# Graph attention: the mean over the nodes from one matmul for four batches, spread over the partitions by a DMA

### Which function is being tuned?

```python
feat_proj = (feats @ fc_w + fc_b).reshape(bs, n, HEADS, dim).transpose(0, 2, 1, 3)
q = feat_proj @ q_w + q_b
k = feat_proj @ k_w + k_b
logits = q + jnp.swapaxes(k, -1, -2)
masked = logits + (1.0 - adj_mat[:, None]) * NEG
masked = jax.nn.leaky_relu(masked, negative_slope=0.01)
attn = jax.nn.softmax(masked, axis=-1)
out = attn @ feat_proj
out = out.transpose(0, 2, 1, 3).reshape(bs, n, HEADS * dim)
out = out @ fp_w + fp_b + feats
gnn = jax.nn.sigmoid(out)
x = _layernorm(x + gnn, axis=-1)
```

### What was edited?

TensorE now does one matmul for a group, with the four columns of `x_sum` as stationary operand, so that the result has four partitions (one row of 128 for each batch). ScalarE copies these rows to `mean_rows` with the factor 1/N. GpSimd's queue stores them to `mean_dram` and, when the store has landed, loads them back, broadcast to 128 partitions, into `mean_out`. For batch 0, `add_mean` moves from after head 6 to after head 7. The wait of TensorE in `bias` is now for `mean_rows`, and that of `add_mean` is for the broadcast DMA.

```diff
--- before.py
+++ after.py
@@ -82,6 +82,7 @@
         cols = [sb(f"cols{n}", [P, NC, P]) for n in range(2)]
         x_sum = [sb(f"x_sum{n}", [P, GROUP]) for n in range(2)]
         x_copy = sb("x_copy", [P, N])
+        mean_rows = [sb(f"mean_rows{n}", [GROUP, D]) for n in range(2)]
         mean_out = [sb(f"mean_out{n}", [P, GROUP, D]) for n in range(2)]
 
 
@@ -106,6 +107,7 @@
         result = [sb(f"result{n}", [P, NC, D]) for n in range(2)]
 
         first_dram = nc.dram_tensor("first_dram", [H, N], F32, kind="Internal").ap()
+        mean_dram = nc.dram_tensor("mean_dram", [2, GROUP, D], F32, kind="Internal").ap()
         rows_dram = nc.dram_tensor("rows_dram", [2, P, N], F32, kind="Internal").ap()
 
         ps_head = [pb(f"ps_head{n}", [P, 2, 512]) for n in range(2)]
@@ -148,7 +150,9 @@
         s_xsum = sem("x_sum_ready")
         s_C_ps = sem("first_C_spread_in_psum")
         s_mean_ps = sem("mean_out_in_psum")
-        s_mean = sem("mean_out_ready")
+        s_mean_rows = sem("mean_rows_ready")
+        s_mean_st = sem("mean_rows_stored")
+        s_mean = [sem(f"mean_out_broadcast{n}") for n in range(2)]
 
         s_proj_ps = sem("proj_in_psum")
         s_proj_a = sem("proj_copied_by_scalar")
@@ -187,7 +191,7 @@
         STEPS = H + 1
 
         def mean_after(b):
-            return 6 if b == 0 else 5
+            return H - 1 if b == 0 else 5
 
         def acc_steps(b, h):
 
@@ -286,6 +290,18 @@
                 pool.tensor_tensor(x_const[b % 2][:], x_in[b % 3][:], out_const[:].unsqueeze(1).broadcast_to([P, NC, D]),
                                    ALU.add).then_inc(s_xconst, 1)
 
+            def spread_mean(group):
+                pool.wait_ge(s_mean_rows, group + 1)
+                if group > 1:
+                    pool.wait_ge(s_mean[group % 2], 16 * (group // 2))
+                pool.dma_start(mean_dram[group % 2], mean_rows[group % 2][:]).then_inc(s_mean_st, 16)
+                pool.wait_ge(s_mean_st, 16 * (group + 1))
+                if group > 1:
+                    pool.wait_ge(s_acc, STEPS * GROUP * (group - 1))
+                flat = mean_dram[group % 2].unsqueeze(0).rearrange("a b d -> a (b d)")
+                pool.dma_start(mean_out[group % 2][:].rearrange("p b d -> p (b d)"),
+                               flat.broadcast_to([P, GROUP * D])).then_inc(s_mean[group % 2], 16)
+
             pool.wait_ge(s_small, 16)
             load_adj(0)
             pool.wait_ge(s_v[0], 1)
@@ -311,6 +327,10 @@
                     if b > 1:
                         pool.wait_ge(s_res, b - 1)
                     pool.tensor_tensor(rstd[:], var_eps[:], minus_half, ALU.pow).then_inc(s_rstd, 1)
+                if b == 0:
+                    spread_mean(0)
+                if b % GROUP == 2 and b // GROUP + 1 < GROUPS:
+                    spread_mean(b // GROUP + 1)
             for half in range(2):
                 chunks = slice(2 * half, 2 * half + 2)
                 pool.wait_ge(s_var_h, half + 1)
@@ -357,9 +377,9 @@
             def copy_mean(group):
                 act.wait_ge(s_mean_ps, group + 1)
                 if group > 1:
-                    act.wait_ge(s_acc, STEPS * GROUP * (group - 1))
-                act.activation(mean_out[group % 2][:], ps_misc[:].rearrange("p (b d) -> p b d", b=GROUP), ACT.Copy,
-                               scale=1.0 / N).then_inc(s_mean, 1)
+                    act.wait_ge(s_mean_st, 16 * (group - 1))
+                act.activation(mean_rows[group % 2][:], ps_misc[0:GROUP, 0:D], ACT.Copy,
+                               scale=1.0 / N).then_inc(s_mean_rows, 1)
 
             def copy_proj(b, u):
                 half, jc = u // NC, u % NC
@@ -520,7 +540,7 @@
                     pe.wait_ge(s_mats, 16)
                     pe.wait_ge(s_w, EARLY * NC)
                 else:
-                    pe.wait_ge(s_mean, group)
+                    pe.wait_ge(s_mean_rows, group)
                 pe.matmul(ps_misc[:, 0:1], pick_max, row_max[1][:], start=True, stop=True).then_inc(s_bias_ps, 1)
 
             def first_columns():
@@ -542,10 +562,8 @@
                     pe.wait_ge(s_vsum, 3)
                 pe.wait_ge(s_cols, group + 2)
                 pe.wait_ge(s_xsum, GROUP * (group + 1))
-                for n in range(GROUP):
-                    m = pe.matmul(ps_misc[:, n * D:(n + 1) * D], x_sum[group % 2][:, n:n + 1].broadcast_to([P, P]),
-                                  v_sum[:], start=True, stop=True)
-                m.then_inc(s_mean_ps, 1)
+                pe.matmul(ps_misc[0:GROUP, 0:D], x_sum[group % 2][:], v_sum[:], start=True,
+                          stop=True).then_inc(s_mean_ps, 1)
 
             def proj(b, u):
                 half, jc = u // NC, u % NC
@@ -764,7 +782,7 @@
 
             def add_mean(b):
                 dve.wait_ge(s_acc, acc_steps(b, mean_after(b)))
-                dve.wait_ge(s_mean, b // GROUP + 1)
+                dve.wait_ge(s_mean[(b // GROUP) % 2], 16 * (b // GROUP // 2 + 1))
                 for ic in range(NC):
                     n = dve.scalar_tensor_tensor(out=acc[b % 2][:, ic, :], in0=mean_out[(b // GROUP) % 2][:, b % GROUP, :],
                                                  scalar=empty_row[b % 2][:, ic:ic + 1], in1=acc[b % 2][:, ic, :],
```

### Where does the old version spend its time?

One profiled execution on the slowest core, in us unless ns is written; L12 is line 12 of the kernel. 1 busy time (PEld: TensorE's weight loads), 2 busy tenths in 40 slices (PEclk: granted clock), 3 DMA queues, 4 the chain that ended last, 5 costly groups with the idle time before them and its releaser, 6 DMA issues.

```text
span 604.4 us, 12271 instructions
## 1 busy us (share of the span) xinstructions
PE 594.0 (98%) x4506; PEld 523.0 (87%) x4506; DVE 534.6 (88%) x1203; ACT 329.6 (55%) x1143; POOL 52.8 (9%) x56
## 2 busy tenths in 40 slices
PE   9999999999999999999999999999999999999994
PEld 5778989989898898989889898898989889898994
DVE  2986998989989899898989989899898989989696
ACT  1476356573655637656473655666455563655533
POOL 2200020010202002020010202002020100100001
PEclk8999999999999999999999999999999999999998
DMA  7738034034261412434035241522434042040001
GB/s 212 192 136 283 1 62 162 23 51 142 54 226 37 126 63 57 157 54 157 19 72 191 53 157 34 132 81 36 158 53 158 19 89 107 15 158 1 19 1 36
DMA packets 33613, 57.21 MB, mean 95 GB/s; under 512 B 1545, under 2 KB 26377, under 8 KB 31505
## 3 DMA queue, kind: packets, MB, share of 16 engines
q1 hardware_dynamic: 24672, 47.40, 23.1%
q0 software_dynamic: 8448, 8.39, 9.3%
q10 hardware_dynamic: 432, 0.63, 0.3%
HBM read 59.55 MB, written 5.26 MB: 107 GB/s over the span
## 4 chain that ended last, share of the span: by engine, by line
PE 95%; DVE 2%; ACT 1%; issue 1%; POOL 0%; POOLq 0%; DVEq 0%
PE ps_head L569 74%; PE ps_proj L564 18%; DVE W L732 1%; PE ps_misc L465 1%; PE ps_head L480 1%; PE ps_misc L546 1%; PE ps_rows L507 0%; ACT G L372 0%; PE ps_misc L537 0%; PE ps_proj L472 0%; PE ps_head L486 0%; DVE acc L761 0%; DVE acc L870 0%; DVE acc L769 0%; PE ps_misc L498 0%
## 5 line engine op out<-in xcount | busy, mean ns | idle before, releaser
L569 PEld LDWEIGHTS ps_head<-G,W 128*128 128x128 f32 x4096 | 468.3, 192 | 33.6 <-issue 33.4
L569 PE MATMUL ps_head<-G,W 128*128 128x129 f32 x4096 | 470.4, 275 | 0.0
L732 DVE SCALAR_TENSOR_TENSOR W<-C_bc,cols,adj 128x512 f32<-128x512 f32 x480 | 342.2, 775 | 0.0
L382 ACT ACTIVATE z<-ps_head,row_inv 128x128 f32<-128x128 f32 x508 | 145.2, 369 | 250.9 <-DVE row_inv L750 250.9
L372 ACT ACTIVATE G<-ps_proj,cols 128x128 f32<-128x128 f32 x480 | 131.5, 412 | 0.2 <-PE ps_proj L564 0.2
L564 PE MATMUL ps_proj<-V,xT 128*128 128x512 f32 x256 | 121.1, 594 | 0.0
L761 DVE TENSOR_TENSOR acc<-z,acc 128x512 f32<-128x512 f32 x111 | 75.9, 684 | 0.1
L564 PEld LDWEIGHTS ps_proj<-V,xT 128*128 128x128 f32 x256 | 43.7, 192 | 31.2 <-issue 31.2
L747 DVE TENSOR_SCALAR row_sum<-ps_head 128x4 f32<-128x4 f32 x127 | 20.1, 158 | 43.9 <-PE ps_head L569 43.7
L313 POOL TENSOR_TENSOR rstd<-var_eps,small 128x4 f32<-128x4 f32 x15 | 15.4, 1029 | 494.1 <-DVE var_eps L792 494.1
L750 DVE RECIPROCAL row_inv<-row_sum 128x4 f32<-128x4 f32 x127 | 22.6, 178 | 4.4
(11 more groups left out here) (77 smaller groups left out, 102.2 us busy)
## 6 DMA issues: line engine op xcount, KB each, us to landing
C_bc<-rows_dram SPq DMA_DIRECT2D x15, 1536.0 KB, 8.8
adj<-in_adjT POOLq DMA_DIRECT2D x16, 512.0 KB, 5.8
C_bc<-rows_dram SPq DMA_DIRECT2D x15, 512.0 KB, 5.2
x_in<-in_x SPq DMA_DIRECT2D x16, 256.0 KB, 2.8
out<-result SPq DMA_DIRECT2D x15, 256.0 KB, 2.4
xT<-in_xT SPq DMA_DIRECT2D x3, 1024.0 KB, 11.0
C_bc<-first_dram SPq DMA_DIRECT2D x1, 1024.0 KB, 6.4
rows_dram<-rows SPq DMA_DIRECT2D x4, 256.0 KB
```

The lines of the kernel that those rows point to most:

```text
L382: a = act.activation(z[h % 2][:, ic, :], head_out(h, slice(0, D))[:, ic // 2, ic % 2, :], ACT.Copy, scale=row_inv[h % 2][:, ic:ic + 1])
L569: return pe.matmul(ps_head[n % 2][:, ic // 2, o:o + COLS], W[n % NP][:, jc, ic * P:(ic + 1) * P], G[(n // H) % 2][:, jc, n % H, :], start= ...
L732: dve.scalar_tensor_tensor(out=W[n % NP][:, jc, :], in0=C, scalar=t_cols[:, jc, h:h + 1], in1=adj[b % 3][:, jc, :], op0=ALU.max, op1=ALU.m ...
```

### What were the times without the change?

| what | value |
|---|---|
| time, median of 3 runs | 608.23 us (608.2 to 608.56) |
| the profiled execution's own time | 606.19 us |
| its span | 604.4 us |
| TensorE matmul (PE) busy | 594.0 us, 98% |
| VectorE (DVE) busy | 534.6 us, 88% |
| ScalarE (ACT) busy | 329.6 us, 55% |
| GpSimd (POOL) busy | 52.8 us, 9% |
| mean granted TensorE clock | 0.993 of full speed |

### What was expected?

TensorE was taken to bound the kernel: six records of 0.11 us fewer a group, 2.7 us over four groups, less 0.3 us for the narrow operand, with no new wait reaching TensorE, gave 605.8 us (range 604.9 to 607.4 us).

### What happened to the run time?

New time over old: 0.9968, so close to no change.

The changed kernel takes 605.54 us (median of 18 runs, 603.65 to 607.28); the kernel before, beside it on the same chip, takes 608.18 us (18 runs, 606.16 to 608.68). The ratio is 0.9968, 95% interval 0.9958 to 0.9979.

What follows compares the result with a forecast made beforehand.

Steps and rivals of the forecast that it cites:

- only TensorE's queue counts: Whole kernel: TensorE is busy 98% of the span, so what leaves its queue leaves the time, unless something new makes it wait.
- ScalarE's shorter copy: ScalarE's copy of the mean, 0.61 us, gets shorter; claimed to be worth nothing, as ScalarE idles.
- the sum behind it: Four mean groups on TensorE: 2.7 us saved, less 0.3 us in all for the narrow operand.
- what the forecast called faster: Outcome for the whole kernel: chance of faster 0.82, within 0.2% 0.13, slower 0.05.
- the cost of the narrow operand: Mean matmul on TensorE: going from four stationary columns back to full width may cost a little, 0.3 us in all.
- The step on the new wait: Group 0: broadcast lands at 65 to 67 us; VectorE keeps 1.9 us slack, so waiting 1 or 2 us shouldn't reach TensorE.
- The strongest way to the other side: Group 0's broadcast lands near 72 us, VectorE stands still, TensorE waits some 4 us for z: 609.6 us; slower 0.05.

### Why was the prediction right, and where it was not?

**The main cause, and its size.** The change is faster because it takes three of four mean matmuls out of TensorE's queue, which bounds the kernel (98% busy, 95% of the chain that ended last). Each of the four groups gained 0.37 to 0.40 us where nothing else came between. With the four matmuls put back and the store and the broadcast kept, the gain was gone (a stretch of the run with one group's mean in it took 144.56 us, against 144.55 us before the change and 144.18 us after it). From the last attention matmul ahead of the mean to the first behind the next projection TensorE took 2.72 us before and 2.34 us after, 0.38 us less, which is the whole gain of such a stretch. So the forecast that only TensorE's queue counts, and that ScalarE's shorter copy (0.25 us in place of 0.61 us) is worth nothing, was right.

**The time.** The forecast was 605.8 us (604.9 to 607.4 us); the median was 605.54 us. But the sum behind it said 2.4 us of gain, and the change itself brings 1.2 us in the profiled executions behind the first 30 us, and 1.3 to 1.5 us between runs in the same band of times. Some 1.2 us of the 2.64 us between the medians is the luck of the starts. The first 12 us of an execution can take up to 2 us more or less, and the times fall into bands about 2 us apart (606.5 and 608.4 us before, 605.1 and 606.9 us after). Two executions with the same work behind the start (574.5 us) show it: they took 606.19 and 608.12 us, and one was already 1.95 us behind the other 30 us in. That every run's band comes from its start is not shown. Of 18 runs each, 12 of before and 6 of the changed kernel were in the late band. In a second set of runs the changed kernel had 8 of 12 there and the one before 17 of 35, and the medians were 0.43 us apart. So the forecast time came out nearly right by luck: two misses, told below, were made up for by the starts. The real gain is 0.2% of the time, at the edge of what the forecast called faster.

**The step that failed most: the cost of the narrow operand.** The forecast took 0.11 us for each record, six records less a group, and 0.3 us off over all four groups for the operand of four columns. The records themselves were sized right: with an operand padded to 128 columns, a group gained 0.67 us, which is six times 0.11 us. With four columns it gained 0.38 us, so that the narrow form costs 0.29 us a group, some 1.2 us in all, nearly four times what was taken off. The weight loads show how: the four-column load started at 53.19 us with its own matmul, not 0.11 us ahead, and the next full load started 0.31 us later, only with its own matmul. At full width the loads started at 51.94 and 52.16 us, each 0.11 us ahead of its matmul. The trace of before held a sign of it: its 32-column load of `w_rows` started at 66.35 us with its own matmul, and the head's load behind it at 67.35 us with its own. The Trainium skill, "TensorE: Matmul & The Clock Gate", Part 3, "The mechanism", says that weight loads overlap with running matmuls only when the row group differs, but also that a load into the background weight buffer is pulled ahead. Here the full-width loads overlapped on the same 128 rows, and the narrow one, also on 128 rows, did not, so the row group does not explain the difference; the measurement decides. Why the narrow load does not run ahead stays open.

**The step on the new wait: VectorE's slack.** The forecast had the broadcast land in time, and it did: it was issued at 62.97 us, landed 3.7 us later and was used at 68.79 us. It looked for the danger in that landing, and gave VectorE a slack of 3.0 us to the matmuls that want z (ScalarE's scaled head result), of which the moved addition would leave 1.9 us. There it missed. At the place that it named TensorE did not wait, but the slack was about 1.55 us, since the tightest place is some 16 us later, where the projection waits for ScalarE's copies of `G`, which stand behind z in its queue. And a second lateness came in that the forecast had not seen. GpSimd waited 33.1 us for the mean rows with its later work behind the wait, so its `x_const` addition slid from 54.8 us, where it did VectorE no harm that counted, to 64.3 us, beside VectorE's weights. Four weights took 3.48 us in place of 2.71 us, and one of the four had all of the difference (1.49 us, the others some 0.74 us). The 0.77 us and the moved 1.14 us of additions made VectorE 1.90 us late and TensorE lost 0.36 us, once.

Two runs show that the moved addition needs the collision beside it to cost anything. Moved alone, it cost nothing (VectorE 1.12 us late). With GpSimd's store and broadcast put behind its `x_const` addition, and the moved addition kept, the weights took 2.71 us, VectorE was 1.13 us late, and the stretch of the run that holds the wait took 144.17 us in place of 144.52 us. With four mean matmuls put back the collision was longer (3.79 us for four weights), VectorE was 2.21 us late, and TensorE lost 0.65 us. 1.90 less 0.36 and 2.21 less 0.65 are both about 1.55 us, the slack. No run had the collision without the moved addition; that its 0.77 us alone would stay within the slack is inferred. The Trainium skill, "SBUF — State Buffer", "Who interferes with whom", says that a VectorE instruction with two SBUF inputs contends with a GpSimd instruction that reads SBUF; the weights read `C_bc` and `adj`, the addition reads `x_in`, and the 3.48 and 3.79 us agree.

**The strongest way to the other side** was a broadcast that lands near 72 us. It landed at 66.7 us in an execution that was 1.5 us behind, so that way was not near.

### What carries over to other kernels?

An instruction taken from the bounding engine is worth its pitch only if the one in its place overlaps with its neighbours as the old one did. Try a small stationary operand padded to full width with zeros: here it saved 0.29 us for each matmul, and the execution behind the first 30 us became 2.3 us shorter than before the change, in place of 1.2 us. A wait put into the queue of an idle engine moves all that stands behind it; look up what that is, and whom it will meet on its new place. And where the first microseconds run at a pace that differs between executions, compare kernels from a common instruction behind the start, since the difference of two medians of 18 runs was off by 1.2 us, nearly as much as the change itself.

### What did the hardware show that I had not expected?

- A matmul with four stationary columns between full-width ones held TensorE for 0.49 to 0.51 us (0.89 us less the gain of 0.38 to 0.40 us), and one with 128 columns for 0.22 us.
- The same opening matmuls ran differently from one execution to another. Two records of 512 columns took 1.02 us in the kernel before, at a granted clock of 1.00, and the clock stood at half (1.2 GHz, 0.50 in the row from 9 to 10 us) just behind them. In four executions that started later they took 1.91 or 1.92 us, and the rows up to 12 us show a granted clock of 1.00 all the same. In two others (full width, and four matmuls put back) they took 1.81 and 1.65 us with the clock at 0.50 from 8 to 11 us, and TensorE also waited 0.6 to 0.7 us for the load of `xT` ahead of them. Group 0's row-max matmul started anywhere from 29.90 to 31.95 us in seven profiled executions.
- GpSimd's addition of `x_const` beside VectorE's weights did not always cost VectorE. Where it started at 64.32 us, ahead of the weights at 64.68 us, it took its usual 1.29 us and one weight took 1.49 us in place of 0.74 us. Where it started at 56.06 us, behind weights begun at 53.73 us, it took 2.12 us itself and the four weights their 2.71 us.
- Behind the start the stretches repeat to 0.01 us from one execution to another (144.18 and 144.18 us in two traces of the changed kernel), so that 0.3 us was read from one trace, where 12 runs left an interval of 2 us.
